# The output projection of an AdaLN transformer layer written out by tiles, and gate_up with weights in one part

## The diff under test

In gate_up's weights the scales are no longer multiplied in when the codes are decoded; the codes alone are stored and go to TensorE in one part, with the two parts of h, so two matmuls stand where three did. Each of the four chunks of the contraction then goes to a PSUM bank of its own; ScalarE scales the first of each pair of chunks into SBUF, VectorE scales the second and adds the first, and GpSimd adds the two pairs. The scales are loaded as rows, widened, and transposed on TensorE in the output projection. gate_up's order is now feature tile, block of 512 tokens, gate or up, written out. In the output projection z and reciprocals have buffers for two whole tiles, loaded two tiles ahead; the h parts are written in place, without staging and DMA; the first tile comes in pieces of 2, 2, 4 and 8 heads; the tiles are written out instead of looped; and all 16 blocks of w_o are split in attention. xn and h32 have one buffer instead of two. The diff, cut to its core:

```diff
+    codes: object
+    scales: object
     loaded: object
-    hi: object
-    lo: object
+    scales_ready: object
     def load(self, eng, hbm, n):
-        eng.dma_start(self.raw[:, :, :, :].rearrange("p c m n -> p (c m n)"),
-                      hbm["wgu"][bass.ds(n, 1), :, :].rearrange("a p n -> (a p) n")).then_inc(self.loaded, 16)
-    def make_hi(self, nc, act, n, m):
-        act.wait_ge(self.loaded, 16 * (n + 1))
-        nc.scalar.activation(self.parts[m][0][:, :, :], self.raw[:, :, m, :], ACT.Copy).then_inc(self.hi, 1)
-    def make_lo(self, nc, dve, n, m):
-        dve.wait_ge(self.hi, 2 * n + m + 1)
-        nc.vector.tensor_tensor(self.parts[m][1][:, :, :], self.raw[:, :, m, :],
-                                self.parts[m][0][:, :, :].bitcast(F32), ALU.subtract).then_inc(self.lo, 1)
+        eng.dma_start(self.codes[:, n % 2, :].bitcast(F32), hbm["wgu"][n]).then_inc(self.loaded[n % 2], 16)
+    def code(self, n, c, m):
+        return self.codes[:, n % 2, (2 * c + m) * P:(2 * c + m + 1) * P]
+    def scale(self, n, c, m):
+        at = 2 * (DC * n + c) + m
+        return self.scales[:, at:at + 1]
...
     Z_DMAS = 2
-    DEQ_OPS = 9
+    OPS_BEFORE = (0, 8, 16)
+    DEQ_OPS = 25
     LOADS = {0: 2, 1: 2, 2: 1}
...
-                sp.dma_start(qscale[:, :], gu_scales[bass.ds(h, 1), k, :].to_broadcast([P, D])) \
-                  .then_inc(qscale_loaded, 16)
...
                 load_piece(h, 2)
             save_z(h, 3)
+            if last:
+                for n in range(3, 8):
+                    load_wo(n)
             save_z(h, 4)
             if last:
-                for n in range(3, 5):
+                for n in range(8, 13):
                     load_wo(n)
...
             base = PIECES * h + k
-            made = DEQ_OPS * base
...
+                ins.then_inc(deq_step, 1)
             pool.wait_ge(unpacked, 3 * (base + 1))
-            pool.wait_ge(qscale_loaded, 16 * (base + 1))
             wait_for(pool, deq_saved, 16 * base)
-            wait_for(pool, deq_step, made)
-            nc.gpsimd.tensor_tensor(deq_b[:, :], qscale[:, :], halves_wide, ALU.mult).then_inc(deq_step, 1)
-            nc.gpsimd.tensor_scalar(sign_f, words[:, :], -0.25, 1.0, ALU.mult, ALU.add).then_inc(deq_step, 1)
-            nc.gpsimd.tensor_scalar(deq_a[:, :], code[:, :], 4.0, -16.0, ALU.max, ALU.add).then_inc(deq_step, 1)
-            pool.wait_ge(deq_step, made + 3)
-            nc.gpsimd.tensor_tensor(sign_f, sign_f, deq_b[:, :], ALU.mult).then_inc(deq_step, 1)
-            nc.gpsimd.tensor_scalar(code_f, code[:, :], 1.0, None, ALU.mult).then_inc(deq_step, 1)
-            pool.wait_ge(deq_step, made + 5)
-            nc.gpsimd.tensor_tensor(deq_a[:, :], deq_a[:, :], code_f, ALU.add).then_inc(deq_step, 1)
-            nc.gpsimd.tensor_scalar(deq_b[:, :], code_f, 6.0, 2.0, ALU.max, ALU.mult).then_inc(deq_step, 1)
-            pool.wait_ge(deq_step, made + 7)
-            nc.gpsimd.tensor_tensor(deq_a[:, :], deq_a[:, :], deq_b[:, :], ALU.add).then_inc(deq_step, 1)
-            pool.wait_ge(deq_step, made + 8)
-            nc.gpsimd.tensor_tensor(deq_a[:, :], deq_a[:, :], sign_f, ALU.mult).then_inc(deq_step, 1)
+            wait_for(pool, deq_step, made[0])
+            then(nc.gpsimd.tensor_tensor(turn[:, :], zeros[:, 0:1], zeros[:, 0:1], ALU.add))
+            then(nc.gpsimd.tensor_scalar(sign_f, words[:, :], -0.125, 0.5, ALU.mult, ALU.add))
+            then(nc.gpsimd.tensor_scalar(deq_a[:, :], code[:, :], 4.0, -16.0, ALU.max, ALU.add))
+            then(nc.gpsimd.tensor_scalar(deq_b[:, :], code[:, :], 6.0, 2.0, ALU.max, ALU.mult))
+            pool.wait_ge(deq_step, made[0])
+            then(nc.gpsimd.tensor_tensor(deq_a[:, :], deq_a[:, :], deq_b[:, :], ALU.add))
+            if k == 2:
+                pool.wait_ge(qscale_loaded, 16 * (h + 1))
+                then(nc.gpsimd.tensor_tensor(sign_f, sign_f, qscale[:, :], ALU.mult))
+            then(nc.gpsimd.tensor_scalar(code_f, code[:, :], 1.0, None, ALU.mult))
+            pool.wait_ge(deq_step, made[0])
+            then(nc.gpsimd.tensor_tensor(deq_a[:, :], deq_a[:, :], code_f, ALU.add))
+            pool.wait_ge(deq_step, made[0])
+            then(nc.gpsimd.tensor_tensor(deq_a[:, :], deq_a[:, :], sign_f, ALU.mult))
...
                 decode_piece(h, 1)
             if last:
-                for n in range(WO_EARLY):
+                for n in range(H):
...
     wo = [part[:, :, :].rearrange("p c (a n) -> p (c a) n", n=D) for part in (hT_hi, hT_lo)]
-    stage = sb("wo_stage", [P, 2, RW, D], F32)
-    zt = sb("o_z", [P, 2, HH, P], F32)
-    scales = sb("o_scales", [P, 2, HH, P], F32)
-    zs = [sb(f"o_z{n}", [P, 2, HH, P], F32R) for n in ("hi", "lo")]
+    zt = sb("o_z", [P, 2, H, P], F32)
+    scales = sb("o_scales", [P, 2, H, P], F32)
+    zs = [sb(f"o_z{n}", [P, H, P], F32R) for n in ("hi", "lo")]
     xt = sb("o_x", [P, 2, D], F32)
     x1 = sb("o_x1", [P, 2, D], F32)
-    xn = sb("o_xn", [P, 2, D], F32)
-    h32 = sb("o_h32", [P, 2, D], F32)
-    hs = [sb(f"o_h{n}", [P, 2, D], F32R) for n in ("hi", "lo")]
+    xn = sb("o_xn", [P, D], F32)
+    h32 = sb("o_h32", [P, D], F32)
...
-    z_loaded = [sem(f"z_loaded{n}") for n in range(2)]
+    ps_scales = ph.enter_context(nc.psum_tensor("o_psscales", [P, 512], F32))
+    def parts(t):
+        return [(0, 2), (2, 4), (4, 8), (8, 16)] if t == 0 else [(0, 8), (8, 16)]
...
+        def load_part(t, k):
+            a, b = parts(t)[k]
+            if t >= 2:
+                sp.wait_ge(z_lo, part_holding(t - 2, b - 1) + 1)
+            sp.dma_start(zt[:, t % 2, a:b, :], hbm["zT"][t, :, a:b, :]).then_inc(z_loaded[t % 2][k], 16)
+            row = hbm["recips"][t:t + 1, a:b, :].rearrange("a h n -> a (h n)")
+            sp.dma_start(scales[:, t % 2, a:b, :].rearrange("p h n -> p (h n)"),
+                         row.to_broadcast([P, (b - a) * P])).then_inc(scales_loaded[t % 2][k], 16)
+        def load_x(t):
+            if t >= 2:
+                sp.wait_ge(x1_ready, t - 1)
+            sp.dma_start(xt[:, t % 2, :], x[tokens(t), :]).then_inc(x_loaded[t % 2], 16)
+        def load_tile(t):
+            for k in range(len(parts(t))):
+                load_part(t, k)
+            load_x(t)
+        load_tile(0)
+        load_tile(1)
+        sp.dma_start(s_half[:, :], gu_scales.rearrange("n k (c p) -> (n k c) p", p=P)).then_inc(s_loaded, 16)
         for n in range(2):
-            sp.wait_ge(h_saved[n], 2 * 16 * (NT // 2 - n))
+            gu.load(sp, hbm, n)
+        for t in range(2, NT):
+            load_tile(t)
+        for n in range(2):
             sp.wait_ge(x1_saved[n], 16 * NT // 2)
...
-            if not last:
-                scale_half(tile.after(), 0)
-                scale_half(tile.after(), 1)
-        scale_half(FIRST, 0)
-        scale_half(FIRST, 1)
-        token_tiles(pool, step)
+        for p, (t, k) in enumerate(PARTS):
+            a, b = parts(t)[k]
+            uses = t // 2 + 1 if k < 2 else 1
+            pool.wait_ge(z_loaded[t % 2][k], 16 * uses)
+            pool.wait_ge(scales_loaded[t % 2][k], 16 * uses)
+            nc.gpsimd.tensor_tensor(zt[:, t % 2, a:b, :], zt[:, t % 2, a:b, :], scales[:, t % 2, a:b, :], ALU.mult) \
+              .then_inc(z_scaled, 1)
...
+        def part_hi(t, k):
+            a, b = parts(t)[k]
+            act.wait_ge(z_scaled, PART_AT[t, k] + 1)
+            if t:
+                act.wait_ge(part_done, part_holding(t - 1, b - 1) + 1)
+            nc.scalar.activation(zs[0][:, a:b, :], zt[:, t % 2, a:b, :], ACT.Copy).then_inc(z_hi, 1)
+        def modulate(t):
+            act.wait_ge(t_ready, t + 1)
+            if t:
+                act.wait_ge(h_lo, t)
+            for c in range(DC):
+                nc.scalar.activation(h32[:, c * P:(c + 1) * P], ps_t[:, t % 2, c * P:(c + 1) * P],
+                                     ACT.Identity, bias=shift_b[:, c:c + 1], scale=scale_b[:, c:c + 1]) \
+                  .then_inc(h_ready, 1)
+            act.wait_ge(h_ready, DC * (t + 1))
+            nc.scalar.activation(hT[0][:, :, tokens(t)], h32[:, :].rearrange("p (c n) -> p c n", c=DC), ACT.Copy) \
+              .then_inc(h_hi, 1)
...
+        def part_lo(t, k):
+            a, b = parts(t)[k]
+            dve.wait_ge(z_hi, PART_AT[t, k] + 1)
+            nc.vector.tensor_tensor(zs[1][:, a:b, :], zt[:, t % 2, a:b, :], zs[0][:, a:b, :].bitcast(F32),
                                     ALU.subtract).then_inc(z_lo, 1)
...
+        def residual(t):
+            dve.wait_ge(part_done, part_holding(t, H - 1) + 1)
+            if t >= 2:
+                dve.wait_ge(x1_saved[t % 2], 16 * (t // 2))
+            done(nc.vector.tensor_tensor(x1[:, t % 2, :], ps_o[:, t % 2, :], gate_a[:, :], ALU.mult))
+            dve.wait_ge(x_loaded[t % 2], 16 * (t // 2 + 1))
+            nc.vector.tensor_tensor(x1[:, t % 2, :], x1[:, t % 2, :], xt[:, t % 2, :], ALU.add).then_inc(x1_ready, 1)
             dve.wait_ge(x1_ready, t + 1)
```

(222 more changed lines are left out.)

170 lines of the change are left out of this document (56 added, 114 removed).

## The program it belongs to

```python
k, q, v = (einsum('ihd,bpd->biph', W, x) for W in (W_K, W_Q, W_V))
attn = softmax(where(causal, einsum('biph,biqh->biqp', k, q), -1e10) / sqrt(128))
z = einsum('biqp,biph->biqh', attn, v)
attn_out = einsum('df,bqf->bqd', W_O, z_flat)           # z_flat: tokens x (16 heads * 128)

w = LUT[code] * scale[group of 128 inputs, output]      # LUT: 0 .5 1 1.5 2 3 4 6 and their negatives
gate, up = split(h @ w_gu.T)
y = (silu(gate) * up) @ w_down.T
ffn_out = y / sqrt(mean(y * y) + 1e-6)

h = layernorm(x) * (1 + ca) + sa ; x = x + ga * attn_out(h)
h = layernorm(x) * (1 + cb) + sb ; x = x + gb * ffn_out(h)
```

## Where the time went without the edit

| what | value |
|---|---|
| median of 3 runs | 2,338.56 us (2,337.83 to 2,340.6) |
| profiled execution | 2,341.84 us, span in the trace 2,339.8 us |
| mean granted TensorE clock | 0.982 of full |
| TensorE matmul busy | 2,235.7 us, 96% of the span |
| VectorE, ScalarE, GpSimd busy | 1,218.2, 975.6, 632.7 us |
| DMA | 133.32 MB, mean 57 GB/s |
| output projection, 1,710 to 1,950 us | TensorE busy share below that of the stages around it |
| gate_up, 1,960 to 2,200 us | TensorE busy throughout |

### Its profile

One profiled execution on the slowest core, in us unless ns is written; L12 is line 12 of the kernel. 1 busy time (PEld: TensorE's weight loads), 2 busy tenths in 40 slices (PEclk: granted clock), 3 DMA queues, 4 the chain that ended last, 5 costly groups with the idle time before them and its releaser, 6 DMA issues. The chain is left out here.

```text
span 2339.8 us, 38212 instructions
## 1 busy us (share of the span) xinstructions
PE 2235.7 (96%) x12912; PEld 1909.9 (82%) x12912; DVE 1218.2 (52%) x2846; ACT 975.6 (42%) x1852; POOL 632.7 (27%) x470
## 2 busy tenths in 40 slices
PE   5899999999999999999999999999958888999899
PEld 3788888888888888888888888888847676888787
DVE  7364655656565565656555464555635553111465
ACT  4354544545455454545545454555523322111211
POOL 3435262543526254352601011010333330000000
PEclk8999999999999999999999999999979999999999
DMA  5111111101111110111100000000157763000121
GB/s 193 39 46 35 35 34 41 51 23 45 34 34 34 43 49 23 45 34 34 34 30 24 14 20 11 25 9 26 37 177 227 215 215 108 18 27 27 37 67 63
DMA packets 102320, 133.32 MB, mean 57 GB/s; under 512 B 9984, under 2 KB 68224, under 8 KB 102272
## 3 DMA queue, kind: packets, MB, share of 16 engines
q1 hardware_dynamic: 84128, 120.62, 16.2%
q10 hardware_dynamic: 18144, 12.06, 1.6%
HBM read 90.83 MB, written 33.95 MB: 53 GB/s over the span
## 5 line engine op out<-in xcount | busy, mean ns | idle before, releaser
L963 DVE TENSOR_SCALAR_CACHE_REDUCE probs<-ps_s 128x512 f32<-128x512 f32 (+3 forms) x640 | 371.2, 607 | 263.2 <-PE ps_t L830 116.8
L974 DVE TENSOR_TENSOR pT_lo<-ps_t,pT_hi 128x512 fp32r<-128x512 f32 (+3 forms) x640 | 368.6, 605 | 242.8 <-ACT pT_hi L895 241.6
L895 ACT ACTIVATE pT_hi<-ps_t 128x512 fp32r<-128x512 f32 (+3 forms) x640 | 318.7, 531 | 230.4 <-PE ps_t L830 229.6
L906 ACT ACTIVATE probs<-probs,rmin 128x128 f32<-128x128 f32 (+15 forms) x256 | 308.1, 1203 | 150.1 <-DVE rmin L967 124.9
L190 PE MATMUL ps_z<-pT_hi,v_hi 128*128 128x256 f32 (+1 forms) x1152 | 333.7, 290 | 0.3 <-issue 0.3
L190 PE MATMUL ps_p<-hT_hi,w_hi 128*128 128x512 f32 x768 | 320.7, 418 | 8.3 <-POOL halves L708 3.7
L191 PE MATMUL ps_z<-pT_lo,v_hi 128*128 128x256 f32 (+1 forms) x1152 | 324.8, 282 | 0.0
L192 PE MATMUL ps_z<-pT_hi,v_lo 128*128 128x256 f32 (+1 forms) x1152 | 324.7, 282 | 0.0
L830 PE MATMUL ps_t<-ident,probs 128*128 128x128 f32 x2176 | 309.6, 273 | 8.3 <-ACT probs L906 5.8
L192 PE MATMUL ps_p<-hT_hi,w_lo 128*128 128x512 f32 x768 | 303.5, 395 | 0.0
L191 PE MATMUL ps_p<-hT_lo,w_hi 128*128 128x512 f32 x768 | 301.6, 393 | 0.0
(11 more groups left out here) (146 smaller groups left out, 3685.7 us busy)
## 6 DMA issues: line engine op xcount, KB each, us to landing
scratch_zT<-z SPq DMA_DIRECT2D x256, 64.0 KB, 1.6
o_z<-scratch_zT SPq DMA_DIRECT2D x32, 512.0 KB, 4.6
o_scales<-scratch_recips SPq DMA_DIRECT2D x32, 512.0 KB, 5.7
w_raw<-in_w_qkv SPq DMA_DIRECT2D x16, 768.0 KB, 4.7
p_wmod<-in_w_mod SPq DMA_DIRECT2D x6, 1024.0 KB, 10.9
words<-in_gu_packed SPq DMA_DIRECT2D x44, 128.0 KB, 3.4
scratch_wgu<-deq_a SPq DMA_DIRECT2D x22, 256.0 KB, 2.0
g_wraw<-scratch_wgu SPq DMA_DIRECT2D x11, 512.0 KB, 3.5
```

The source lines that it names most:

```text
L895: nc.scalar.activation(pT[0][:, slot, i % 2, 0:w], ps_t[:, (chunks_before(i) + u) % 2, 0:w], ACT.Copy).then_inc(t_hi, 1)
L906: nc.scalar.activation(probs[:, i % 2, 0:w], probs[:, i % 2, 0:w], ACT.Exp, bias=rmin[:, i % 2:i % 2 + 1], scale=-1.0, accum_out=sums[:, i ...
L963: nc.vector.tensor_scalar(probs[:, i % 2, c * BT:c * BT + w], ps_s[:, at % NB, 0:w], 1.0, None, ALU.mult, ALU.min, accum_out=least).then_i ...
L974: nc.vector.tensor_tensor(pT[1][:, slot, i % 2, 0:w], ps_t[:, (chunks_before(i) + u) % 2, 0:w], pT[0][:, slot, i % 2, 0:w].bitcast(F32), A ...
```

## Forecast, written ahead of the run

The prediction took VectorE to become gate_up's limit, at 2.05 us a step and 180 us for the stage. It summed 2338.6 - 57 (gate_up) + 2 (its end) - 40 (output projection) = 2244 us, range 2208 to 2282.

## On the chip

Change in run time: -5.3%.

The changed kernel takes 2,216.49 us (median of 4 runs, 2,214.8 to 2,218.55); the kernel before took 2,338.49 us beside it. The ratio is 0.9473, 95% interval 0.9458 to 0.9488: 122 us, or 5.3%, faster. The profiled execution has a span of 2,214.6 us against 2,339.8 us.

A forecast was written before the change was run, and what follows sets the result against it.

The forecast's parts named there:

- fewer columns on TensorE in gate_up: In gate_up, 704 of 1,056 matmuls remain, 158 us instead of 237: saves 79 us only if other engines keep up.
- VectorE's product: In gate_up, half a product per step, 0.69 us alone or 1.28 beside GpSimd; VectorE becomes the limit at 2.05 us.
- The 1.28 us: Time of an add of SBUF tiles beside GpSimd in the projection stage, used for VectorE's product in gate_up.
- The way to a slower kernel: GpSimd's adds stretch VectorE's PSUM operations to 1.28 us, gate_up takes 282 us, about 2375 us; chance of slower 0.04.
- The output projection: Stage and its start: 40 us less in all, from fewer waits for z parts and matmuls at full rate.
- The small first pieces: At the output projection's start, they take a third off the longest wait for z parts, 16.6 us.
- the second buffer: In the output projection, two whole tiles hide the load; the single buffer makes the 47.0 us wait for z parts.
- the copies of h: In the output projection, copies through DMA, sharing a DMA system 0.71 busy, go away; no separate size given.
- full rate: In the output projection, 832 instructions need 187 us at full rate instead of 216 at the present rate.
- The shorter decode on GpSimd: GpSimd's decode gets shorter ahead of the stage and moves the end by little; no size given.
- the four more splits: Four more splits of w_o ahead of the stage move the end by little; no size given.
- A gap 2 us longer behind gate_up: At gate_up's end, the longer chain gives back about 2 us.

## Review

### Why the prediction came out as it did

**The main cause: fewer columns on TensorE in gate_up, 80 of 125 us.** The kernel before multiplied two parts of each weight; with the scales taken out, the codes need one part, and 704 matmuls remain of 1,056. The stage went from 241.9 to 161.8 us. With a third matmul put back and all else left, it took 241.8 us again and the kernel 2,294.32 us. The prediction named this mechanism and priced it rightly at 79 us if nothing else limits, but booked only 57 us.

**The mis-sized term: VectorE's product, and with it the saving of gate_up.** The forecast had VectorE become the limit, at 2.05 us a step (gate or up for one block of 512 tokens, 88 in all) and 180 us for the stage. The step was made of two operations that read PSUM, at 0.75 us each, and half a product of two SBUF tiles, which was put between 0.69 and 1.28 us and taken near 1.1. The first came as forecast, 0.747 us; the product took 0.681. By durations that makes 1.83 us, but VectorE's rows overlap by some 0.09 us where one follows on another: in a window of 40 us, at 1.80 us a step, VectorE was busy 37.33 us, which is 1.68 us a step, while TensorE never paused. So TensorE stayed the limit. Of the 23 us missing in this term, 18 are the product (0.2 us a step too much); the other 5 come from the stage before, set at its pure matmul rate, 237 us, where it took 241.9.

The 1.28 us was a mean read as a cost. In ten of the 16 executions of that residual add in the kernel before, the shortest is 691 ns, the median 693 and the longest 2,802:

```profile
L1168 DVE TENSOR_TENSOR o_x<-o_x x10: 691/693/2802, 1758.3 to 1887.7; 128x512 f32<-128x512 f32 x10
```

Six of the ten took 0.69 us. The other four, 2.17 to 2.80 us, each began while a GpSimd operation was under way. One such meeting in the kernel before:

```profile
1814.07 2.40 POOL L1124 TENSOR_TENSOR o_z<-o_z,o_scales 128x1024 f32<-128x1024 f32 x1 [2.94 <-DMA o_scales<-scratch_recips]
1814.21 2.80 DVE L1168 TENSOR_TENSOR o_x<-o_x 128x512 f32<-128x512 f32 x1
```

GpSimd ends at 1,816.47 us, and the add 0.54 us later. In gate_up the program puts the product 0.17 us ahead of GpSimd's add, so that GpSimd pays (1.68 us instead of 1.29) and has the time. With the product moved behind the next PSUM operation, so that it meets the add midway, it took 1.06 us, the stage 173.3 us and the kernel 2,231.07 us; in the meeting looked at it too ended 0.54 us after the add. The Trainium skill, page "SBUF — State Buffer", section "Who interferes with whom", says that a VectorE operation with two SBUF inputs and a GpSimd operation that reads SBUF contend for an exclusive lock, and that the order of issue decides which blocks; both orders in these runs agree. It also says that a VectorE operation with at most one SBUF input, outside the modes that use two ports, doesn't contend; the 0.747 us beside a GpSimd that is busy 32.80 of 40 us agrees.

**The way to a slower kernel** that the prediction gave was that GpSimd's adds would stretch VectorE's operations from PSUM to 1.28 us as well. They took 0.747 us, so it did not come. Its 2,375 us also doesn't follow from its own step: 88 steps of 3.2 us are 45 us above the 237 us, which would give 2,384 us.

**The output projection: the sum met by luck, the reason half wrong.** The forecast was 40 us for the stage and its start; 39.3 us came (7.2 at the start, 32.1 in the stage). The forecast's own terms, 29 us from the matmul rate and a third of the 16.6 us wait at the start, make only 35.

The small first pieces were to take that third, 5.5 us, off the wait at the start. The gap ahead of the first matmul fell by 7.2 us, but a wait of 5.2 us for the first tile's last piece came up behind it, inside the stage. All waits for z parts at the start fell from 16.6 to 14.6 us only. No run took the pieces away.

For the rest the forecast named two causes, the second buffer and the copies of h. With one buffer for all tiles the kernel took 2,216.64 us, no change. With one buffer, and the load of x put back ahead of the last part as it stood before, the projection took 229.5 us, about the time of before, without any copy of h. With one buffer and the h copies put back instead, it took 205.7 us. So in the single-buffer kernel it was a load waiting for the residual of an earlier tile, and holding back the z load behind it in the same queue, that kept TensorE waiting; the copies add some 13 us when the order is good. The forecast didn't name the order of the loads at all. The two don't simply add: the kernel before had both and took 227.3 us, no more than with the order alone. Nor was the order changed alone in the kernel before, where the load queue waited 57.1 us for residuals against 101.8 us in that run; that it was the cause there too is likely but not shown. Whether two buffers would have hidden the old order was not run either, so the second buffer may still be worth something under other orders.

The forecast's "full rate" was right where nothing waits: 185 instructions in 40 us at a granted clock of 1.00, against 154 at 0.93 before. The waits of TensorE explain less than the whole: those for z parts inside the stage fell from 30.3 to 5.2 us while one of 3.0 us, for the widened scales, was added: 22.1 of the 32.1 us. The other 10 us are what is left over; they go with the granted clock, which stood at 0.93 to 0.98 in the three 40 us windows from 1,760 to 1,880 us before and at 1.00 in all three after, and no run separates them. The forecast's 187 us for the stage came with the new projection beside the old gate_up, 186.8 us; in the changed kernel it took 195.2.

**Attention: forecast as next to nothing, 8.3 us came.** The shorter decode on GpSimd was held to move the end by little. But VectorE unpacks the next piece in a fixed place of its own order, and the words can only be loaded when GpSimd has finished the piece before. That wait, 11.4 us over 10 heads, is gone. With two unused operations (2.5 us on GpSimd) added to each gate_up piece it came back as 14.3 us, and a head took 102.5 us instead of 101.6 (102.2 before). As the scales' loads stayed out in that run, a longer decode is enough to bring the loss. Of the 8.3 us, 6.6 lie between the first head's reciprocals and the last's (1,521.6 us before, 1,515.0 after), and the other 1.7 are an early start of this one execution. With the old decode and all 16 w_o blocks split in attention the same stretch took 1,522.2 us, so the four more splits gave nothing back.

**Ends of stages.** A gap 2 us longer behind gate_up was forecast, 3.0 us came.

The sum, 2,244 us, lies 28 us above the measured 2,216.49. By the traces 23 us of it are from gate_up and 8 us from attention; the rest, which includes the difference between one execution and the median, is within 3 us.

### What to carry to other kernels

Where a product is made of hi and lo parts, look for a factor that can be pulled out so that one operand is exact: the matmul that goes is worth its full streaming time, as long as every engine behind it stays under TensorE's step. Before a mean from the profile goes into a sum, look at minimum, median and maximum of the same line; a mean of 1,282 ns was a 693 ns operation that sometimes waited. Where an engine's operations follow on each other, take its busy time in a window and not the sum of durations: 1.68 us a step against 1.83 here. And in a queue of loads, put what waits for a late event behind what could already go: with a single buffer that was worth 36.7 us, more than the 32.1 us that the rewriting took off the stage. When a first wait gets shorter, look whether another has come up behind it, as the 5.2 us did here.

### What the runs showed of the hardware

A VectorE operation on two SBUF tiles and a GpSimd operation on SBUF exclude each other for nearly their whole length, and the first to begin goes on unharmed: 0.68 and 1.68 us in one order, 1.06 and 1.30 us in the other. With a GpSimd operation of 2.40 us in front, an add of 0.69 us took 2.80 us. In both cases the one that waited ended 0.54 us after the other, less than its own 0.68 or 0.69 us. VectorE operations with one operand in PSUM took 0.73 to 0.75 us in both orders. A start 0.17 us ahead of GpSimd or 0.14 us behind it thus decides which of two engines pays, and it is worth choosing the one with time to spare.
